# Sorting a graph's edges with ranks and permutation matmuls, and building the adjacency in half-width buckets

**Trace summary.** One profiled execution on the slowest core, in us unless ns is written; L12 is line 12 of the kernel. 1 busy time (PEld: TensorE's weight loads), 2 busy tenths in 40 slices (PEclk: granted clock), 3 DMA queues, 4 the chain that ended last, 5 costly groups with the idle time before them and its releaser, 6 DMA issues. The chain is left out here.

```text
span 3937.6 us, 67114 instructions
## 1 busy us (share of the span) xinstructions
PE 3091.8 (79%) x22117; PEld 2319.9 (59%) x22118; DVE 1716.6 (44%) x3345; ACT 828.5 (21%) x1590; POOL 827.8 (21%) x561
## 2 busy tenths in 40 slices
PE   4298945999999999999995573938788887874786
PEld 2266633556778888788884462836555664563565
DVE  8421105883121111211116554164766576668342
ACT  0101100110000000100001341102534653552353
POOL 2777773000001111011104422100000000001222
PEclk9999977999999999999997695969778887885798
DMA  3013322001200000000002463010000000002565
GB/s 99 6 34 79 77 47 53 0 0 46 53 20 28 14 28 24 16 24 24 24 0 55 124 216 84 20 51 16 5 13 12 1 13 13 13 9 83 172 176 128
DMA packets 88960, 187.07 MB, mean 48 GB/s; under 512 B 18672, under 2 KB 60126, under 8 KB 85784
## 3 DMA queue, kind: packets, MB, share of 16 engines
q1 hardware_dynamic: 54902, 98.69, 7.8%
q10 hardware_dynamic: 13818, 50.88, 4.8%
q0 software_dynamic: 20128, 36.02, 4.7%
HBM read 138.54 MB, written 50.46 MB: 48 GB/s over the span
## 5 line engine op out<-in xcount | busy, mean ns | idle before, releaser
L1387 PE MATMUL ps<-whi,hT_hi 128*125 128x384 f16 (+1 forms) x1840 | 622.7, 338 | 53.1 <-DVE early_lo L980 22.5
L1388 PE MATMUL ps<-wlo,hT_hi 128*125 128x384 f16 (+1 forms) x1840 | 621.6, 338 | 0.0
L1389 PE MATMUL ps<-whi,hT_lo 128*125 128x384 f16 (+1 forms) x1840 | 620.7, 337 | 0.0
L1451 PE MATMUL ps<-y_hi,adj 125*125 125x384 f16 (+1 forms) x1500 | 496.3, 332 | 20.4 <-DVE y_lo L980 20.4
L1452 PE MATMUL ps<-y_lo,adj 125*125 125x384 f16 (+1 forms) x1500 | 495.7, 331 | 0.0
L421 POOL CAST whi<-wraw 128x2304 f16<-128x2304 f32 (+4 forms) x34 | 67.5, 1986 | 1867.1 <-PE ps L1389 1755.9
L437 POOL DMA_INDIRECT edge_slots<-packed,addr x320 | 393.7, 1230 | 166.3 <-issue 166.3
L991 DVE SCALAR_TENSOR_TENSOR acc<-ps,inv_cnt,acc 125x384 f32 (+1 forms) x180 | 115.2, 640 | 521.5 <-PE ps L1452 521.5
L1387 PEld LDWEIGHTS ps<-whi,hT_hi 128*125 x1840 | 254.1, 138 | 121.9 <-issue 57.0
L1389 PEld LDWEIGHTS ps<-whi,hT_lo 128*125 x1840 | 254.2, 138 | 65.7
L1388 PEld LDWEIGHTS ps<-wlo,hT_hi 128*125 x1840 | 254.4, 138 | 64.5
(11 more groups left out here) (277 smaller groups left out, 6073.4 us busy)
## 6 DMA issues: line engine op xcount, KB each, us to landing
wraw<-in_rel SPq DMA_DIRECT2D x6, 1568.0 KB, 7.2
wraw<-in_wi SPq DMA_DIRECT2D x8, 1152.0 KB, 5.5
w_raw<-in_wo SPq DMA_DIRECT2D x8, 1152.0 KB, 8.0
wraw<-in_w SPq DMA_DIRECT2D x8, 1152.0 KB, 5.8
w_raw<-in_w SPq DMA_DIRECT2D x8, 1152.0 KB, 8.4
wraw<-in_rel SPq DMA_DIRECT2D x6, 1344.0 KB, 6.1
wraw<-in_rel SPq DMA_DIRECT2D x6, 1152.0 KB, 5.6
token_rows<-packed_rows SPq DMA_DIRECT2D x20, 336.0 KB
```

Source lines behind the costliest of these rows:

```text
L1387: pe.matmul(p, xh, wh, start=first, stop=False)
L1388: pe.matmul(p, xh, wl, start=False, stop=False)
L1389: return pe.matmul(p, xl, wh, start=False, stop=last)
L1451: pe.matmul(ps[:TP, 2 + u, 0:Oc], x, ys_hi[:TP, s, 0:Oc], start=(s == 0), stop=False)
```

**Timings so far.**

| what | us |
|---|---|
| median of three runs | 3935.03 (3934.64 to 3943.94) |
| the profiled execution | 3939.49, span 3937.6, mean granted clock 0.88 |
| TensorE busy, whole span | 3091.8 (79%) |
| first product matmul starts at | 178.93 |
| stretch 270 to 621: TensorE busy | 244.72 of 351.00, clock 0.85 |
| GpSimd's 320 indirect writes | 393.7 busy, 1.230 each |
| one-hot matmuls, 1080 | 225.4 busy, first in 620 to 630, last in 900 to 920 |

**Computes.**

```python
def rgcn_conv(h, src, dst, edge_type, w_rel, w_root, bias):
    xw = jnp.einsum('nd,rde->rne', h, w_rel)
    msg = xw[edge_type, src]
    onehot = jax.nn.one_hot(edge_type, NUM_REL, dtype=h.dtype)
    count = jax.ops.segment_sum(onehot, dst, num_segments=num_nodes)
    inv = jnp.where(count > 0, 1.0 / jnp.maximum(count, 1.0), 0.0)
    msg = msg * inv[dst, edge_type][:, None]
    agg = jax.ops.segment_sum(msg, dst, num_segments=num_nodes)
    return agg + h @ w_root + bias
```

**Change tried.** No edge goes through DRAM. The ranks are computed for 60 buckets (each of the 30 split by the half of the destination), between the row tiles of the first product; VectorE picks them with a predicated copy. Each of the 320 columns of 125 edges is then moved to its slot by matmuls: two 125 x 128 matrices that hold destination and source at the edge's lane, times a 125 x 495 one-hot of the tile, summed over all columns in two PSUM banks, five columns behind each row tile of the next products. GpSimd splits all weights and no longer scatters; the normalization's root comes right behind the first split. The adjacency is built from 60 buckets with a destination one-hot of 625 columns, four buckets in flight in PSUM. The three one-hot buffers stay.

```diff
+HALF = N // 2
+HALVES = 2 * NBUCKET
 UNIT = 3
+PERM = 5
+BANKS2 = ((0, 512), (512, HALF - 512))
 
 
...
-    UNITS = E // (UNIT * 128) + NBUCKET + 1
+    UNITS = E // (UNIT * 128) + HALVES + 1
     ETILES = UNIT * UNITS
-    PAD_EDGE = (N + 50) * 128 + 127
...
-        oh_dst = sb("oh_dst", [128, UNIT, N], F16, onehot)
-        oh_src = sb("oh_src", [128, UNIT, TP], F16, onehot)
+        oh_dst = sb("oh_dst", [128, UNIT, HALF + 1], F16, onehot)
+        oh_src = sb("oh_src", [128, UNIT, TP + 1], F16, onehot)
...
+        perm_tile = sb("perm_tile", [128, PERM, ETILES + 1], F16, edge)
+        perm_dst = sb("perm_dst", [128, PERM, 128], F16, edge)
+        perm_src = sb("perm_src", [128, PERM, 128], F16, edge)
...
+        def early_columns(n, m):
+
+            if n < 7:
+                return range(PERM * (NT * (n - 1) + m), PERM * (NT * (n - 1) + m + 1))
+            first = 6 * NT * PERM
+            return range(first + (EJ - first) * m // NT, first + (EJ - first) * (m + 1) // NT)
...
-            split_to(1)
-            pool.wait_ge(sem("padded"), 48)
-            pool.wait_ge(sem("addr_ready"), 1)
-            for j in range(EJ):
-                if j == 30:
-                    power("n0", rstd)
-                pool.indirect_dma_start(edge_dram[:, :], bass.IndirectOffsetOnAxis(ap=addr[:EP, j:j + 1], axis=0),
-                                        packed[:EP, j:j + 1], None).then_inc(sem("scattered"), 16)
-            split[0] = FIRST_LATE
+            split_to(0)
+            power("n0", rstd)
             split_to(FIRST_LATE + 1)
...
                         if z == 0:
-                            early_split(2)
-                        if z + 1 < 2 * NREL:
-                            early_split(3 + z)
+                            act.wait_ge(sem("slots_ready"), 1)
...
-            act.wait_ge(sem("scattered"), 16 * EJ)
-            act.dma_start(sorted_p[:, :], edge_dram.rearrange("(p t) o -> p (t o)", p=128)).then_inc(sem("sorted_in"), 16)
-            for r in range(NREL):
+            for r in range(2):
                 act.wait_ge(sem(f"early_out{r}"), 2 * EARLY_STORES)
-            act.nop().then_inc(sem("adj_free"), 2)
+            act.nop().then_inc(sem("adj_free"), 4)
             act.wait_ge(sem("y_full"), 8 * NT)
             load_back(0)
-            with act.Fori(0, NBUCKET // 2) as bh:
-                for u in range(2):
-                    act.wait_ge(sem("adj_full"), 2 * bh + u + 1)
-                    act.activation(row(adj, 2 * bh + u, 0, N), ps[:TP, 3 * u:3 * u + 3, :].rearrange("p a b -> p (a b)")[:, :N],
-                                   ACT.Copy).then_inc(sem("adj_free"), 1)
+
+            def adjacency(first, last):
+
+                with act.Fori(first, last) as bq:
+                    for q in range(4):
+                        act.wait_ge(sem("adj_full"), 4 * bq + q + 1)
+                        act.activation(row(adj, 2 * bq + q // 2, HALF * (q % 2), HALF * (q % 2 + 1)),
+                                       ps[:TP, 2 * q:2 * q + 2, :].rearrange("p a b -> p (a b)")[:, :HALF],
+                                       ACT.Copy).then_inc(sem("adj_free"), 1)
+
+            adjacency(0, 9)
+            act.wait_ge(sem("early_out2"), 2 * EARLY_STORES)
+            adjacency(9, NBUCKET // 2)
...
+            for b in range(HALVES):
+                dve.tensor_scalar(mask[:EP, b, :], bucket[:EP, :], float(b), None, ALU.is_equal).then_inc(sem("masks"), 1)
...
+            then(dve.tensor_tensor_scan(cum[:124, 1:EJ + 1], ps[:124, 2, 0:EJ], zeros[:124, 0:EJ], 0.0, ALU.add, ALU.add))
...
+            def select(b):
+
                 dve.wait_ge(sem("ranks"), b + 1)
-                then(dve.scalar_tensor_tensor(slot_part[:EP, b % 2, :], ps[:EP, 2 + b % 4, :EJ], first_slot[:EP, b:b + 1],
-                                              mask[:EP, b, :], ALU.add, ALU.mult))
-                signal(dve.tensor_tensor(slot[:EP, :], slot[:EP, :], slot_part[:EP, b % 2, :], ALU.add), "rank_used", b + 1)
...
+            def permute(j, k):
+
+                dve.wait_ge(sem("perm_free"), j + 1)
+                lane = cols(lane_f, j, 1, EP)
+                dve.tensor_scalar(perm_tile[:EP, k, 0:ETILES], iota_n[:EP, :ETILES], cols(tile_f, j, 1, EP), None, ALU.is_equal)
+                dve.tensor_scalar(perm_dst[:EP, k, :], iota_n[:EP, :128], lane, cols(dst1, j, 1, EP), ALU.is_equal, ALU.mult)
+                dve.tensor_scalar(perm_src[:EP, k, :], iota_n[:EP, :128], lane, cols(src1, j, 1, EP), ALU.is_equal, ALU.mult
+                                  ).then_inc(sem("perm_ready"), 1)
+
...
+            def embed():
+
+                for t in range(3):
+                    for m in range(NT):
+                        e, row_, one = acc[:TP, m, D:896], bias_b[:TP, 128 * t:128 * (t + 1)], share[:TP, t, m:m + 1]
+                        if t == 0:
+                            ins = dve.tensor_scalar(e, row_, one, None, ALU.mult)
+                        else:
+                            ins = dve.scalar_tensor_tensor(e, row_, one, e, ALU.mult, ALU.add)
+                    then(ins)
+
+            normalize_stats("n0", embed)
+            for m in range(NT + 2):
+                if m < NT:
+                    normalized(acc[:TP, m, 0:D], m).then_inc(sem("h0_ready"), 1)
+                if m >= 2:
+                    low_parts("t0", m - 2, 7, False)
...
+                    if when == "early":
+                        for m in range(NT):
+                            if n:
+                                for j in early_columns(n, m):
+                                    permute(j, j % PERM)
+                            left(m)
+                            if n == 0:
+                                for b in range(6 * m, 6 * m + 6):
+                                    select(b)
+                        if n == 0:
+                            slots_of_edges()
...
-            dve.wait_ge(sem("sorted_in"), 16)
-            dve.tensor_scalar(sorted_i[:, 0, :], sorted_p[:, :], 7, None, ALU.arith_shift_right)
-            then(dve.tensor_scalar(sorted_i[:, 1, :], sorted_p[:, :], 127, None, ALU.bitwise_and))
-            then(dve.tensor_copy(sorted_f[:, :, :], sorted_i[:, :, :]))
+            dve.wait_ge(sem("perm_free"), PERM + EJ)
+            for q in range(2):
+                ins = dve.tensor_scalar(sorted_f[:, q, :], ps[:, 2 + q, 0:ETILES], -1.0, None, ALU.add)
+            then(ins)
+
+            def onehots(t, u, c0):
+
+                e = UNIT * t + u
+                dve.wait_ge(sem("onehot_free"), e + 1)
+                dve.tensor_scalar(oh_src[:, u, 0:TP], iota_n[:, :TP], sorted_f[:, 1, bass.ds(e, 1)], None, ALU.is_equal)
+                dve.tensor_scalar(oh_dst[:, u, 0:HALF], iota_n[:, c0:c0 + HALF], sorted_f[:, 0, bass.ds(e, 1)],
+                                  None, ALU.is_equal).then_inc(sem("onehot_ready"), 1)
 
             with dve.Fori(0, NBUCKET) as b:
-                lo = dve.value_load(tstart_i[0:1, bass.ds(b, 1)], min_val=0, max_val=UNITS - 1)
-                hi = dve.value_load(tstart_i[0:1, bass.ds(b + 1, 1)], min_val=1, max_val=UNITS)
-                with dve.Fori(lo, hi) as t:
-                    for u in range(UNIT):
-                        dve.wait_ge(sem("onehot_free"), UNIT * t + u + 1)
...
+                lo = dve.value_load(tstart_i[0:1, bass.ds(2 * b, 1)], min_val=0, max_val=UNITS - 1)
+                for h in range(2):
+                    hi = dve.value_load(tstart_i[0:1, bass.ds(2 * b + h + 1, 1)], min_val=1, max_val=UNITS)
+                    with dve.Fori(lo, hi) as t:
+                        for u in range(UNIT):
+                            onehots(t, u, HALF * h)
+                    lo = hi
...
+            def rank(b):
+
+                p = ps[:EP, 2 + b % 6, :EJ]
+                pe.wait_ge(sem("columns_ready"), 1)
+                if b >= 6:
+                    pe.wait_ge(sem("rank_used"), b - 5)
+                pe.matmul(p, before[:EP, :EP], mask[:EP, b, :], start=True, stop=False)
+                pe.matmul(p, pick_row[:124, b:b + 1].to_broadcast([124, EP]), col16[:124, :],
+                          start=False, stop=True).then_inc(sem("ranks"), 1)
+
+            def permute(j, k):
+
+                pe.wait_ge(sem("perm_ready"), j + 1)
+                for q, t in enumerate((perm_dst, perm_src)):
+                    ins = pe.matmul(ps[:, 2 + q, 0:ETILES], t[:EP, k, :], perm_tile[:EP, k, 0:ETILES],
+                                    start=(j == 0), stop=(j == EJ - 1), skip_group_check=True)
+                ins.then_inc(sem("perm_free"), 1)
...
+                    if when == "early":
+                        for m in range(NT):
+                            pe.wait_ge(sem("y_free"), NT * n + m + 1)
+                            node_rows(K, m, w, ps[:TP, m % 2, 0:Oc]).then_inc(sem("y_full"), 1)
+                            if n == 0:
+                                for b in range(6 * m, 6 * m + 6):
```

(181 more changed lines are left out.)

94 lines of the change are left out of this document (27 added, 67 removed).

**Effect.** Faster: a run takes 1.6% less time than it did.

The changed kernel takes 3875.88 us in the median of four runs (3868.76 to 3878.5) against 3934.84 us before (also four runs). That is 59 us faster; the two medians give a ratio of 0.985, the estimate on record is 0.9844 with an interval of 0.9823 to 0.9865. The forecast was 3810 us, 125 us faster, with a range of 3772 to 3858: less than half of the gain came, and the time lies above the range.

A forecast was written before the change was run, and what follows sets the result against it. The prediction took the sort to bound the kernel up to the adjacency. A 61 us earlier start plus a 74 us shorter adjacency, counted as 125 us, gave 3810 us, range 3772 to 3858.

The forecast's parts named there:

- both gains: Ahead of and in the adjacency: 61 us earlier start and 74 us shorter phase, nearly all on the path.
- the price of a bucket start: Adjacency: about 0.8 us for each of 60 starts, beside 166 us of pairs, together 214 us against 288.
- Both waits for the sort: Before and behind the products: normalization's 37.4 us and TensorE's 81.8 us go with the scatters; first product near 70 us.
- The eight products plus the sort on TensorE: Ahead of the adjacency: products 320 us, ranks 16 us, edge columns 133 us; sort and products end near 560 us.
- hold-ups: Sort among the products: GpSimd's weight splits may hold up VectorE's small operations per edge column; 20 us allowed.
- a pair of one-hots every 0.46 us: Adjacency: with 625 columns VectorE issues a pair every 0.46 us instead of 0.62.
- the count of 360 tiles: Adjacency: buckets of 667 edges still need two units each, so 360 tiles stay, 166 us.
- The odd width and the odd offset of 625: Adjacency one-hots: may cost VectorE some of the phase's gain, stretching the range upward; no separate size given.
- only 125 of the 135 us: Whole kernel: 61 us earlier start and 74 us shorter phase, counted as 125 us, so 3810 us.
- the low clock and the zero matmuls: Adjacency, rival in the both-engines constant-bounds run: these and the three-one-hot ring keep it above 225 us; no chance given.
- The forecast's way to a slower kernel: Permutation lockstep adds 1.1 us per edge column, doubled bucket starts eat the adjacency's 74 us: about 4080 us; slower 0.03.

**Why the forecast was wrong in size.**

The change takes the 320 indirect writes of the edge sort out of the kernel, sorts with matmuls among the first products instead, and builds the adjacency with one-hots of 625 columns in place of 1250, in 60 buckets in place of 30. The forecast was 3810 us, 125 us faster, at most 3858; measured were 3876 us, 59 us faster. The direction was right and both gains came, but each at about half its size: the adjacency starts 33 us earlier, not 61, and is 30 us shorter, not 74.

The main cause of the miss, and the step that failed, is the price of a bucket start. Each engine loads the bounds of its next bucket into registers, and there are twice as many starts. The forecast had 0.8 us for a start and no row behind it; 1.45 us were measured. With the loads taken out of VectorE's and TensorE's loops and all else kept, the kernel took 3801.15 us, 75 us less than the changed one.

Point by point, with the adjacency counted from the first destination one-hot to the end of the last one-hot matmul:

- **Both waits for the sort would go: right.** The normalization's wait of 37.4 us and TensorE's of 81.8 us behind the products are gone. The first product starts at 75.11 us, not 178.93; 70 was forecast, 5 us too early.
- **The eight products plus the sort on TensorE, about 490 us with 20 us for hold-ups: the hold-ups were sized too small.** A product with 50 permutations takes 60.7 us on TensorE, as summed, but came out at about 67 us (GpSimd's splits of the weights follow one another at 198.33, 265.43, 331.37 us). While GpSimd splits a weight, in two operations of 2.80 and 6.11 us, VectorE's operations of 0.34 and 0.31 us last 2.50 and 6.18 us. The Trainium skill, "SBUF — State Buffer", section "SBUF: two separate sides", says that some VectorE operations and GpSimd share a pair of ports that one of them holds for a whole instruction. The trace agrees: the held operations end within 0.15 us of GpSimd's. The permutations in hand run out, TensorE idles 25.2 us in seven waits and restarts at half clock (granted clock 0.50 from 207.5 to 212.0 us, 0.50 to 0.70 in the 4 to 7 us behind the other waits; matmuls of 0.62 us, not 0.37). With the splits cut to 16 columns the adjacency began 43 us earlier, at 550.7 in place of 593.8 us. The forecast had 20 us for this, 23 too few.
- **VectorE would issue a pair of one-hots every 0.46 us: exact.** So was the count of 360 tiles. The odd width and the odd offset of 625 cost nothing that shows: the destination one-hot takes 375 to 387 ns over all 360, in both halves.
- **Each of the 60 bucket starts would cost 0.8 us: this is the step that failed.** The adjacency takes 253 us; less 360 x 0.46 = 166, that leaves 87 us, 1.45 us a start. 214 us had been forecast, so 39 us are missing here. In the trace VectorE idles 28 times for 1.6 us as its outer loop turns and waits 33 us more for TensorE, which loads its own bounds. Constant bounds on VectorE alone gave 28 us, on both engines 83 us (3792.6 us; the adjacency 172 us). With the inner loops kept and only the loads gone it was 179 us: the loads are 74 us, the inner loops 7.
- **The price stood in the trace of the kernel before.** Its adjacency took 288 us by the forecast's own reading; less 360 x 0.62 = 223, that leaves 65 us for 30 starts, 2.2 us each (2.0 with the 283 us of the exact rows), nearly three times the 0.8. VectorE's two loads lay in the gap at each of these starts as well. Some 9 us of the 65 belong to a slow first bucket, with a VectorE operation of 5.26 us; without them it is still 1.9 us a start. Halving the width did not uncover the starts, it doubled their number: with full-width one-hots, and the new sort kept, the kernel took 3900.48 us and the adjacency 276 us, 53 us of it beyond the pairs; with half width it is 87. So of the 58 us that 0.16 us less for 360 pairs save, some 34 went back and 23 remained.
- **The sum of the misses:** 5 us at the head, 23 at the splits, 39 at the bucket starts, 67 in all, against 66 between 3810 and 3876. That it comes out so closely is partly luck. By the forecast's own sum the adjacency would end at 774 us (560 + 214), and it ends at 847, 73 us later. It had nothing for the 7.8 us from the end of the last permutation matmul (586.0) to the first destination one-hot, in which VectorE's first two loads took 1.5 and 3.1 us beside a split of GpSimd, and it counted only 125 of the 135 us that it had found. What follows the adjacency stayed as long as it was, to 2 us, as assumed.

A rival was that the low clock and the zero matmuls set the pace of the adjacency. The granted clock is 0.77 to 0.91 there. With constant bounds on both engines it is 1.00 in the windows from 650 to 750 us and TensorE waits 1.6 us in all for one-hots, although the zero matmuls are the same: the low clock followed from the gaps. In the full-width adjacency the clock is 1.00 in spite of the gaps; TensorE is busy for some 46 of 50 us there, in the changed kernel for about 16 of 20. The forecast's way to a slower kernel, both engines in lockstep through five permutation buffers at half clock, did not come about outside the splits.

What stays open: how the loads' 74 us divide between the loads themselves (0.3 us each, 90 on VectorE and 75 on TensorE), the work on registers behind each of them, and the gaps' lower clock; what TensorE's loads cost the adjacency by themselves (no kernel here had loads on VectorE only); and how much a full-width kernel would gain without its loads. Nor was it tried to move the splits to other engines, so it is shown what they cost, not what their best place is.

**What to carry to other kernels.**

When work is cut into more, shorter loop bodies, price the start of one first, from the trace at hand: take the length of the whole stretch, subtract the steady steps, and divide by the number of starts. Read the gap itself between the last instruction of one body and the first of the next, on each engine, whichever engine the profile names for it. Loop bounds loaded from memory cost 1.2 us a bucket here (74 us over 60), nearly three pairs of one-hots; where the counts are fixed, do without. Loading the bounds further ahead was not tried. And when a new stream of short VectorE operations must feed TensorE, look for long GpSimd operations beside it. The five buffers here did not last for a split's two operations in a row, 2.80 and 6.11 us.

**What the runs showed of the hardware.**

- A load of a loop bound took 0.30 to 0.32 us on VectorE and 0.30 us on TensorE in most cases, but 1.5 and 3.1 us at VectorE's first two. With the work on registers, a start with two loads left VectorE idle for 1.4 us at full width and for 1.6 us at half width.
- At 14 outer turns, two loads each, TensorE waited up to 1.7 us, and the profile puts that down to ScalarE's copy. These waits stayed when only VectorE's loads were taken out (22.9 us in all) and vanished with TensorE's own, so the releaser named was not the cause.
- A single GpSimd operation stretched one VectorE operation from 0.31 to 6.18 us. An addition of two tensors was held as well: the one that forms the slots took 6.17 us, from 133.33 us on, beside a split that ran from 133.03 to 139.15.
- Freeing VectorE alone gave 28 us, both engines 83 us: with three buffers between them a gap on either side stops both.
